# Moving the first gather, one weight split and two idle matmuls around the end of the attention, in a gated cross-attention and mixture-of-experts block on one NeuronCore

## Chip, core and metric

The kernel runs on one NeuronCore of a Trainium2 chip. The metric is the device time of one execution in microseconds. Five engines run side by side, each through its own program in order: TensorE (PE: matmuls), VectorE (DVE), ScalarE (ACT), GpSimd (POOL) and SyncE (SP, which only starts DMA transfers here). They meet only at semaphores, and an instruction that waits holds up everything behind it on its engine.

## What is computed

Input `x` is 4 batches of 512 tokens with 256 features. The reference, cut to what matters:

```python
x = x + tanh(g_xattn) * xattn(ctx, ctx, layernorm(x))      # linear gating, no softmax
# feed-forward block on s = layernorm(x)
q, k, v = s @ Wq + bq, s @ Wk + bk, s @ Wv + bv            # 16 heads of 16
attn = softmax(q @ k.T * 0.25) @ v                         # per head, 512 x 512
r = s + attn @ Wo + bo
xf = layernorm(r) * ln1_g + ln1_b
expert_idx = floor(xf @ router_w + router_b) mod 4         # one expert per token
y = relu(xf @ W1[e] + b1[e]) @ W2[e] + b2[e]               # 256 -> 1024 -> 256, e of the token
out = x + tanh(g_ffn) * (layernorm(xf + y) * ln2_g + ln2_b)
```

## The kernel before

**Attention.** The softmax attention is a pipeline over 256 units `u` (`END` = 256; 64 for each batch, in 4 groups `g` of 16). A unit is one TensorE matmul of 512 scores by 128 keys (`score`) and one exponential on ScalarE (`probabilities`). The row maximum of every score row is found 24 units ahead by a second pass of score matmuls (`score_for_maxima`) and a VectorE reduction of each (`row_maximum`). After the 16 reductions of a group, VectorE negates and transposes them into `mT`. SyncE stores `mT` to `m_dram` and loads it back as two more rows of the stacked queries `QS` (`move_maxima`, semaphores `m_loaded`). The score matmuls of a group wait for that. Every 4 units TensorE also multiplies probabilities by values into the bank `pv` (`weighted_values`, semaphore `pv_done`, 64 in all). After a group, VectorE transposes `pv` (task `av`) and takes reciprocals (`rec`), GpSimd multiplies (`normalised`, tile `an`), and after every second group VectorE transposes back (`aT`). `av` of a group waits for `an` of the group before it.

Side work is placed by tables that give a unit number to each step: `VECTOR`, `GPSIMD`, `QUEUE` and others, read in the loops `for u in range(END + OVER)` of each engine. For the last units they say: GpSimd runs `an` of group 1 of the last batch at u = 228, `ffn_input(2)` at 241, `an` of group 2 at 244 and of group 3 at 260. `ffn_input(2)` is eight elementwise instructions on `t_r`, a store of 512 KB to `tok_dram`, a wait for its landing, and the load of the last residual into `t_r`. VectorE runs `av`, `rec` of group 1 at 226 and 227, `aT` at 230 and the last row maximum right after u = 230; for group 3 `av` stands at 258, `rec` at 259, `aT` at 262.

**First slot.** After the attention, tokens are sorted by expert into slots of 256 rows. The first slot takes tokens of the first batch that belong to expert 0, so that its positions are known early. Its rows are gathered from `tok_dram` by two indirect DMAs on GpSimd (`load_rows`, semaphores `slot_xa`). They are issued at u = `FIRST_GATHER` = 227, behind `routing_constants()` and ahead of `an` of group 1.

**Splits.** The experts' matmuls run on fp32r pairs: a weight `w` becomes `high` (rounded copy) and `low` (w − high). Weight matrices are numbered 2e (W1 of expert e) and 2e + 1 (W2). Matrices 0, 1 and 3 are split by GpSimd during the attention (`SPLITS`). Matrices 2, 4, 5, 6 and 7 (`LATE`) are split behind it: ScalarE makes the high parts (`weights_high`), VectorE the low ones (`split_weights`; matrix 2 in four quarters, `split_quarter`).

**Behind the attention.** TensorE makes the output projection of the last batch in four banks: the products with the first half of `aT`, the residual through an identity matmul (`plus_residual`, which needs the load by `ffn_input(2)`), and after the last `aT` the products with the second half (`last_O`). VectorE takes `bn_stats` of each bank, the router's dots, and a chain of small instructions for the keys, `onehot`, counts, places and the one-hot matrices `lo_hot` and `hi_hot`. TensorE turns those into the list of token numbers (line L1527). Meanwhile TensorE makes the hidden units of the first slot (`up_first`, line L1500), and `keep_busy(2)` puts two matmuls of 512 columns into bank `sc[0]`, whose result nobody reads. Then the second product of the first slot (`down`, line L1549) and the loop over slots follow.

Of the kernel before, what the change touches and what calls it, by code (L numbers as in the profile page):

```python
# [5 lines left out]
fp32 = mybir.dt.float32  # L6
# [3 lines left out]
ALU = mybir.AluOpType  # L10
# [4 lines left out]
def gated_block_kernel(nc, x, ctx, g_xattn, g_ffn, wq, bq, wk, bk, wv, bv, gqw, gkw, wo, bo,  # L15
                       Wq, Bq, Wk, Bk, Wv, Bv, Wo, Bo, router_w, router_b, W1, b1, W2, b2,
                       ln1_g, ln1_b, ln2_g, ln2_b, out):
    B, S, D = x.shape
    H = 16
    DH = D // H  # L20
    E, _, F = W1.shape
    P = 128
# [7 lines left out]
    G = 4  # L30
# [18 lines left out]
    with es:  # L49
# [137 lines left out]
        def sems(names):  # L187
            return [SEMS.setdefault(n, sem(n)) for n in names.split()]
# [20 lines left out]
            "x1_kept x1_held slot_ids slot_free xb_ready slot_out out_stored slot_T slot_xh slot_xT_done")  # L209
        slot_xa = sems("slot_xa0 slot_xa1")  # L210
        hot_done, ids_full, ids_ready = sems("hot_done ids_full ids_ready")
        hid_full, hid_done, hid_split, slot_mv, slot_ve, slot_rstd, z_step, y_full, y_free, w_high, w_split_dve, last_O, xr_done, w_early, xg1_done, x1b_done, early_split, xf_last, first_const, first_step, first_done, first_counts, first_hot, first_full, first_ready = sems(
            "hid_full hid_done hid_split slot_mv slot_ve slot_rstd z_step y_full y_free w_high w_split_dve last_O xr_done w_early xg1_done x1b_done early_split xf_last first_const first_step first_done first_counts first_hot first_full first_ready")

        av_v = av[:, :].rearrange("p (n d) -> p n d", d=32)
        pool_passed, dve_passed = sems("pool_passed dve_passed")
# [230 lines left out]
        def pool_program(pool):  # L447
# [140 lines left out]
            for u in range(END + OVER):  # L588
                for b, what in at(GPSIMD, u):
                    if what[0] == "an":  # L590
                        normalised(b, what[1])
                    if what == "ln0":
                        scale(b)
                    elif what == "bias":
                        bias(b)
                    elif what == "ln1":
                        src_scale(b)
                    elif what == "x1":
                        store_x1(b)
                    elif what == "residual":  # L600
                        residual(b)
                    elif what == "ln2":
                        ffn_scale(b)
                    elif what == "xf":
                        ffn_input(b)
                if u in SPLITS:
                    split_early(*EARLY[SPLITS[u]])
                if u == FIRST_EXPERT - 6:
                    first_constants()
                if u == FIRST_GATHER:  # L610
                    routing_constants()
                    pool.wait_ge(x1_stored, FIRST_BATCHES * 16)
                    pool.wait_ge(xf_stored, FIRST_BATCHES * 16)
                    pool.wait_ge(first_ready, 1)
                    load_rows(slot_x, tok_dram[0:FIRST_BATCHES * S, :], first_ids, slot_xa)
            pool.wait_ge(sc_full, END)
            pool.wait_ge(pv_done, B * 16)
            for a in range(2 * SA):
# [69 lines left out]
        def dve_program(dve):  # L688
# [191 lines left out]
            for u in range(END + OVER):  # L880
                if u + AHEAD < END:
                    row_maximum(u + AHEAD)
                if u == FIRST_EXPERT:
                    first_expert(dve)
                elif u == FIRST_PLACES:
                    first_places(dve)
                elif u == FIRST_PLACED + 1:
                    first_rows(dve)
                elif u == END - 1:
                    dve.wait_ge(sc_full, END - UNITS // 4)  # L890
                    dve.sem_inc(xb_ready, 1)
                    add_bias(dve, 0, 0)
                elif u == END + OVER - 2:
                    x_low(dve, 0)
                for b, tasks in at(VECTOR, u):
                    for task, i in tasks:
                        side_work(task, i, b)
            dve.wait_ge(mv_done[1], B * TT)
            dve.sem_inc(hid_split, 2)
            dve.wait_ge(w2_loaded, W2_LOADS * 16)  # L900
            split_quarter(dve, 0)
            for t in range(TT):
                dve.wait_ge(last_O, t + 1)
                bn[0] += 1
                nc.vector.bn_stats(stats[:, t, :], OUT_BANKS[t][:, 0:D]).then_inc(bn_done, 1)
                if t in (1, 2):
                    split_quarter(dve, t)
            side_work("r", TT, B - 1)
            for t in range(TT):
                side_work("dot", t, B - 1)  # L910
# [218 lines left out]
                yield e, first, end  # L1129
                first = end  # L1130

        LATE = (2, 4, 5, 6, 7)

        def split_weights(eng, ops, done, which):

# [5 lines left out]
        def load_rows(to, dram, at, s):  # L1141
            for a in range(SA):
                nc.gpsimd.indirect_dma_start(to[:, a, :], None, dram, bass.IndirectOffsetOnAxis(ap=at[:, a:a + 1], axis=0)).then_inc(s[a], 16)  # L1143
# [83 lines left out]
        def tail_act(act):  # L1227
# [8 lines left out]
            def weights_high(which):  # L1236
                for w in which:
                    whole, high, low = expert_weights(w)
                    nc.scalar.activation(high, whole, ACT.Identity).then_inc(w_high, 1)
# [13 lines left out]
            x_high(0)  # L1253
            act.wait_ge(w2_loaded, W2_LOADS * 16)
            act.wait_ge(pv_done, B * 16)
            weights_high(LATE[0:2])
            rectify_first(0)
            rectify_first(1)
            act.wait_ge(keys_ready, B)
            for t in range(TT):  # L1260
                act.wait_ge(xg1_done, t + 1)
                nc.scalar.activation(t_r[:, t, :], t_r[:, t, :], ACT.Identity, scale=rstds[:, (B - 1) * TT + t:(B - 1) * TT + t + 1]).then_inc(xr_done, 1)
            weights_high(LATE[2:4])
            rectify_first(2)
            rectify_first(3)
            act.wait_ge(ids_full, 1)
            weights_high(LATE[4:5])
            act.wait_ge(ends_ready, 1)
            x_high(1)
            for e, first, end in expert_slots(act):  # L1270
# [11 lines left out]
        def add_bias(dve, e, n):  # L1282

            for a in range(SA):
                dve.wait_ge(slot_xa[a], n * 16 + 16)
            nc.vector.tensor_tensor(slot_xb[:, :, :], slot_x[:, :, 0:D], b2_bc[:, e:e + 1, :].broadcast_to([P, SA, D]), ALU.add).then_inc(xb_ready, 1)  # L1286

        def split_quarter(dve, part):

            whole, high, low = [t[:, part // 2, part % 2 * 4 * P:(part % 2 + 1) * 4 * P] for t in expert_weights(LATE[0])]  # L1290
            dve.wait_ge(w_high, 1)
            ins = nc.vector.tensor_tensor(low, whole, high.bitcast(fp32), ALU.subtract)
            if part == 3:
                ins.then_inc(w_split_dve, 1)

        def first_link(dve, ins, value):

# [34 lines left out]
        def tail_dve(dve):  # L1332
# [103 lines left out]
                dve.sem_inc(done, n)  # L1436
            split_hidden(0, 0)
            split_hidden(0, 1)
            split_quarter(dve, 3)
            split_hidden(0, 2)  # L1440
            split_weights(dve, nc.vector, w_split_dve, (4,))
            split_hidden(0, 3)
            split_weights(dve, nc.vector, w_split_dve, (5,))
            x_low(dve, 1)
            for e, first, end in expert_slots(dve):
                if e == 0:
                    residual(1)
# [43 lines left out]
        def tail_pe(pe):  # L1491
# [8 lines left out]
                        last = nc.tensor.matmul(first_hid_bank(f), w, slot_xT[:, xp, k, :], start=((k, (xp, wp)) == steps[0]), stop=((k, (xp, wp)) == steps[-1]))  # L1500
                    last.then_inc(hid_full, 1)

            def keep_busy(n):

                for _ in range(n):
                    nc.tensor.matmul(sc[0][:, :], ident[:, :], rows_bc[:, G2:G2 + 2, :].rearrange("p o d -> p (o d)"), start=True, stop=True)

            pe.wait_ge(tok_id, TOK_CONSTS)
            pe.wait_ge(pool_ready, POOL_CONSTS + 2)
            pe.wait_ge(av_done, B * G)  # L1510
# [9 lines left out]
            up_first(2)  # L1520
            up_first(3)
            pe.wait_ge(xg1_done, TT)
            keep_busy(2)
            for t in range(NT):
                if t % 4 == 0:
                    pe.wait_ge(hot_done, (3, 4, 5, 6)[t // 4])
# [97 lines left out]
```

## Time and profile before

| | |
|---|---|
| three runs | 522.32, 525.42, 526.75 us; median 525.42 us |
| profiled execution | 522.09 us, of which the span from first to last instruction is 520.2 us |
| busy share of the span | PE 89%, DVE 74%, ACT 48%, POOL 40% |
| mean granted TensorE clock | 0.947 of 2.4 GHz |
| end of the last `pv` matmul | VectorE's last `av` starts at 360.10 us |
| first `down` matmul of slot 0 | 383.92 us |

The busy shares are averages over stages with different limits. The stretch that the change touches, 338 to 393 us, is read from the timelines of the single engines: each row gives the start, the length, the instruction, and in brackets how long its engine had been idle and what released it. Line numbers are those of the code above.

### The profile page before, as it was taken

Reading aid. Unit: us, or ns where it says so; the run is one execution under the profiler, and the core shown is the slowest. Engines: PE = TensorE matmul, PEld = TensorE weight load, DVE = VectorE, ACT = ScalarE, POOL = GpSimd, SP = SyncE. Lnnn points to the kernel's source line nnn. Section 1 sums busy time; section 2 is a strip of 40 time slices with the busy share of each in tenths; the row PEclk is TensorE's granted clock in tenths of the full one; section 3 lists DMA queues with packets and bytes.
Section 4 is the critical chain, followed back from the end, with each engine's and each line's share of the span. In section 5 each row is a group of like instructions: output and inputs, shape, how many; then the busy total and the mean of one; then the engine's idle time right before and its main releaser. Section 6 shows DMA issues by size and latency. Waiting matters only on the chain. (4 is left out here: it accounts for less than half of the span.)

```text
span 520.2 us, 8403 instructions
## 1 busy us (share of the span) xinstructions
PE 462.3 (89%) x2583; PEld 271.2 (52%) x2583; DVE 386.9 (74%) x858; ACT 249.1 (48%) x499; POOL 206.3 (40%) x286
## 2 busy tenths in 40 slices
PE   3989999999999999999998798969779999999980
PEld 2635453344344345344342233314669899999980
DVE  4654889788778988879979869934987866666661
ACT  2122116656354656344656645648635555555550
POOL 4264304212003512513501553973333666665652
PEclk9999899999998998799999979879969999999995
DMA  8629741662172551235772692012111111112210
GB/s 232 131 88 282 149 89 38 215 207 64 58 161 85 206 200 55 72 103 106 161 238 90 172 198 86 3 45 81 42 40 42 61 60 63 61 54 59 60 60 11
DMA packets 39824, 55.01 MB, mean 106 GB/s; under 512 B 12381, under 2 KB 24171, under 8 KB 39788
## 3 DMA queue, kind: packets, MB, share of 16 engines
q1 hardware_dynamic: 34096, 38.18, 28.0%
q0 software_dynamic: 5200, 15.93, 9.6%
q10 hardware_dynamic: 492, 0.47, 0.3%
q8 instruction: 17, 0.28, 0.2%
q14 instruction: 19, 0.16, 0.1%
HBM read 36.73 MB, written 17.56 MB: 104 GB/s over the span
## 5 line engine op out<-in xcount | busy, mean ns | idle before, releaser
L667 ACT ACTIVATE probs<-sc 128x512 f32<-128x512 f32 x232 | 128.4, 596 | 143.4 <-PE sc L1000 141.3
L813 DVE TENSOR_REDUCE mx<-amax 128x1 f32<-128x512 f32 x256 | 166.0, 677 | 40.1 <-PE amax L988 40.0
L1000 PE MATMUL sc<-QS,KS 50*128 50x512 f32 x232 | 93.1, 477 | 15.9 <-DMA QS<-m_dram 8.2
L988 PE MATMUL amax<-KS,QS 48*128 48x512 f32 x256 | 102.8, 481 | 3.4 <-DVE mx L813 2.8
L1000 PEld LDWEIGHTS sc<-QS,KS 50*128 50x128 f32 x232 | 37.3, 194 | 104.1 <-ACT probs L667 50.3
L988 PEld LDWEIGHTS amax<-KS,QS 48*128 48x128 f32 x256 | 40.9, 191 | 20.1 <-DVE mx L813 13.6
L1549 PE MATMUL amax<-W_hi,hid_hi 128*128 128x256 f32 x160 | 47.5, 297 | 4.0 <-ACT hid_hi L1246 3.0
L1549 PE MATMUL amax<-W_hi,hid_lo 128*128 128x256 f32 x160 | 46.3, 289 | 0.0
L1549 PE MATMUL amax<-W_lo,hid_hi 128*128 128x256 f32 x160 | 46.3, 289 | 0.0
L586 POOL TENSOR_TENSOR an<-av,rec 128x256 f32<-128x256 f32 x16 | 10.2, 639 | 88.0 <-DVE rec L802 87.9
L1012 PE MATMUL pv<-probs,V1b 128*32 128x512 f32 x256 | 39.9, 700 | 1.3 <-ACT probs L667 0.9
L1397 DVE TENSOR_TENSOR hid_lo<-t_a,hid_hi 128x512 fp32r<-128x512 f32 x40 | 28.9, 727 | 12.4 <-ACT hid_hi L1246 12.2
L460 POOL TENSOR_SCALAR var_eps<-mv 128x4 f32<-128x4 f32 x12 | 2.7, 228 | 87.3 <-DVE mv L698 87.3
L1168 POOL DMA_INDIRECT out_dram<-slot_z,ids_now x20 | 25.3, 1263 | 26.5 <-DVE slot_z L1433 23.5
L1012 PE MATMUL pv<-probs,V1a 128*32 128x512 f32 x256 | 34.7, 614 | 0.0
L1549 PEld LDWEIGHTS amax<-W_hi,hid_hi 128*128 128x128 f32 x160 | 31.6, 198 | 4.5 <-ACT hid_hi L1246 3.1
L1245 ACT ACTIVATE t_a<-sc,b_col 128x256 f32<-128x256 f32 x36 | 17.4, 484 | 32.3 <-PE sc L1539 32.3
L1549 PEld LDWEIGHTS amax<-W_hi,hid_lo 128*128 128x128 f32 x160 | 31.7, 198 | 0.0
L1549 PEld LDWEIGHTS amax<-W_lo,hid_hi 128*128 128x128 f32 x160 | 31.7, 198 | 0.0
L1143 POOL DMA_INDIRECT slot_x<-tok_dram,load_next_ids x18 | 19.5, 1083 | 23.2 <-DVE slot_xb L1286 19.2
L1539 PE MATMUL sc<-slot_xT,W_hi 128*128 128x256 f32 x144 | 27.1, 283 | 0.0
L926 PE MATMUL side<-xcT,w_first 128*128 128x512 f32 x44 | 25.4, 689 | 0.0
(307 smaller groups left out, 927.7 us busy)
## 6 DMA issues: line engine op xcount, KB each, us to landing
qk_dram<-HL SPq DMA_DIRECT2D x16, 512.0 KB, 4.4
QS<-qk_dram SPq DMA_DIRECT2D x90, 64.0 KB, 2.9
KS<-qk_dram SPq DMA_DIRECT2D x90, 64.0 KB, 2.9
W_sb<-in_L_ffn_W SPq DMA_DIRECT2D x8, 512.0 KB, 4.0
xc<-in_x SPq DMA_DIRECT2D x4, 512.0 KB, 3.6
xc<-in_ctx SPq DMA_DIRECT2D x4, 512.0 KB, 4.5
tok_dram<-xc POOLq DMA_DIRECT2D x4, 512.0 KB, 3.6
res_dram<-t_a POOLq DMA_DIRECT2D x4, 512.0 KB, 4.6
```

Source lines behind the costliest of these rows:

```text
L667: nc.scalar.activation(probs[:, n % 8, c * 512:(c + 1) * 512], score_bank(u)[:, :], ACT.Exp, scale=SCALE).then_inc(exp_done, 1)
L813: nc.vector.reduce_max(mx[:, to:to + 1], amax[m % 3][:, :], AX.X).then_inc(max_done, 1)
L926: last = nc.tensor.matmul(bank[:, :], w[:, k, c * P:(c + 1) * P], src[:, k, :], start=(k == 0), stop=(k == KD - 1))
L988: nc.tensor.matmul(amax[m % 3][:, :], QS[rows, pair, chunk * P:(chunk + 1) * P], KS[rows, pair, :], start=True, stop=True).then_inc(A_full, 1)
L1000: nc.tensor.matmul(score_bank(u)[:, :], KS[rows, pair, kc * P:(kc + 1) * P], QS[rows, pair, :], start=True, stop=True).then_inc(sc_full, 1)
L1012: last = nc.tensor.matmul(pv[32 * hh:32 * hh + 32, :], V1[b % 2][:, kc, 8 * c + pair, :], probs[:, (2 * r + hh // 2) % 8, c * 512:(c + 1) ...
L1143: nc.gpsimd.indirect_dma_start(to[:, a, :], None, dram, bass.IndirectOffsetOnAxis(ap=at[:, a:a + 1], axis=0)).then_inc(s[a], 16)
L1168: nc.gpsimd.indirect_dma_start(out_rows, bass.IndirectOffsetOnAxis(ap=ids_now[:, a:a + 1], axis=0), slot_z[:, a, :], None, bounds_check=NT ...
L1245: nc.scalar.activation(hid[:, q % 2, f % 2, :], bank, ACT.Relu, bias=bias)
L1397: nc.vector.tensor_tensor(low, hid[:, q % 2, :, :], high.bitcast(fp32), ALU.subtract).then_inc(hid_split, 1)
L1539: last = nc.tensor.matmul(hid_bank[f % 4], w, slot_xT[:, xp, k, :], start=((k, (xp, wp)) == steps[0]), stop=((k, (xp, wp)) == steps[-1]))
L1549: last = nc.tensor.matmul(amax[a][:, 0:D], (hid_hi, hid_lo)[xp][:, f, a * P:(a + 1) * P], w, start=(f == 0 and (xp, wp) == PARTS[0]), stop ...
```

## The change

1. The first slot's gather moves on GpSimd from u = 227 to u = 240, and waits there for the last load of maxima into `QS` as well.
2. The high part of matrix 2 is made by GpSimd at u = 253 instead of by ScalarE behind the attention. VectorE makes the low part in one instruction at u = `END` + 1 = 257, ahead of `av` of group 3, instead of in four quarters behind it. A wait of VectorE for `w2_loaded` goes too.
3. `keep_busy(2)` is removed.
4. In VectorE's tail the low part of slot 1's inputs (`x_low(dve, 1)`) is made before the split of matrix 5 instead of after it.

```diff
                 if u == FIRST_GATHER:
                     routing_constants()
+                if u == FIRST_GATHER + 13:
+                    pool.wait_ge(m_loaded[(B * G - 1) % 2], 32 * (B * G // 2))
                     pool.wait_ge(x1_stored, FIRST_BATCHES * 16)
                     pool.wait_ge(xf_stored, FIRST_BATCHES * 16)
                     pool.wait_ge(first_ready, 1)
                     load_rows(slot_x, tok_dram[0:FIRST_BATCHES * S, :], first_ids, slot_xa)
+                if u == FIRST_GATHER + 26:
+                    whole, high, low = expert_weights(2)
+                    pool.wait_ge(pv_done, B * 16 - 3)
+                    pool.wait_ge(w2_loaded, W2_LOADS * 16)
+                    nc.gpsimd.tensor_copy(high, whole).then_inc(w2_high, 1)
...
+                elif u == END + 1:
+                    split_second_expert(dve)
                 elif u == END + OVER - 2:
                     x_low(dve, 0)
...
-            dve.wait_ge(w2_loaded, W2_LOADS * 16)
-            split_quarter(dve, 0)
             for t in range(TT):
                 dve.wait_ge(last_O, t + 1)
                 bn[0] += 1
                 nc.vector.bn_stats(stats[:, t, :], OUT_BANKS[t][:, 0:D]).then_inc(bn_done, 1)
-                if t in (1, 2):
-                    split_quarter(dve, t)
...
-        LATE = (2, 4, 5, 6, 7)
+        LATE = (4, 5, 6, 7)
...
+        def split_second_expert(dve):
+
+            whole, high, low = expert_weights(2)
+            dve.wait_ge(w2_high, 1)
+            nc.vector.tensor_tensor(low, whole, high.bitcast(fp32), ALU.subtract).then_inc(w_split_dve, 1)
...
             split_hidden(0, 1)
-            split_quarter(dve, 3)
             split_hidden(0, 2)
             split_weights(dve, nc.vector, w_split_dve, (4,))
             split_hidden(0, 3)
+            x_low(dve, 1)
             split_weights(dve, nc.vector, w_split_dve, (5,))
-            x_low(dve, 1)
...
             pe.wait_ge(xg1_done, TT)
-            keep_busy(2)
```

## Rows read from the trace of the kernel before

**Rows 1.** Timeline of VectorE, 336 to 345 us: start, length, instruction, idle before.

```profile
...
336.80 0.23 DVE L802 RECIPROCAL rec<-av 128x16 f32<-128x16 f32 x1
...
341.80 0.71 DVE L805 STREAM_TRANSPOSE aT<-an 128x512 f32<-128x512 f32 x1 [3.04 <-POOL an L586]
...
343.54 0.21 DVE L822 STREAM_TRANSPOSE mT<-mneg 128x32 f32<-128x32 f32 x1
```
**Rows 2.** Timeline of GpSimd, 336 to 362 us.

```profile
...
337.85 0.29 POOL L580 TENSOR_SCALAR_AFFINE_SELECT before<-before 128x128 f32<-128x128 f32 x1
338.70 1.13 POOL L1143 DMA_INDIRECT slot_x<-tok_dram,first_ids  x1 [0.56 <-issue]
340.13 0.97 POOL L1143 DMA_INDIRECT slot_x<-tok_dram,first_ids  x1 [0.30 <-issue]
341.12 0.65 POOL L586 TENSOR_TENSOR an<-av,rec 128x256 f32<-128x256 f32 x1
344.13 2.96 POOL L519 TENSOR_TENSOR t_r<-t_r,rows_bc 128x256 f32<-128x256 f32 x4 [2.36 <-DVE t_r L795]
...
353.72 0.78 POOL L507 DMA_DIRECT2D t_r<-res_dram  x1 [2.75 <-DMA tok_dram<-t_r]
354.52 0.64 POOL L586 TENSOR_TENSOR an<-av,rec 128x256 f32<-128x256 f32 x1
```
**Rows 3.** Tile slot_x, 336 to 356 us: the first gather's landing.

```profile
...
DMA to landing us min/median/max: 3.4/3.4/3.4
```
**Rows 4.** Timeline of TensorE, 342 to 380 us.

```profile
...
343.11 1.06 PE L1012 MATMUL pv<-probs,V1b 128*32 128x512 f32 x8
348.45 0.74 PE L1000 MATMUL sc<-QS,KS 50*128 50x512 f32 x2 [4.28 <-DMA QS<-m_dram]
...
362.65 1.08 PE L1091 MATMUL sc<-w_second,aT 128*128 128x256 f32 x4
...
364.86 0.59 PE L1091 MATMUL side<-w_second,aT 128*128 128x256 f32 x2
...
373.79 1.88 PE L1506 MATMUL sc<-rows_bc,ident 128*128 128x512 f32 x4
377.94 3.00 PE L1527 MATMUL pv<-hi_hot,W_hi 128*128 128x28 f32 x16 [2.27 <-DVE hi_hot L1386]
```
**Rows 5.** Groups of GpSimd instructions, 326 to 337 us: count, busy us, mean ns.

```profile
...
L552 POOL CAST W_hi<-xcT 128x1024 fp32r<-128x1024 f32 x2 | 2.1, 1034 | 0.0
```
**Rows 6.** Source line L1139: VectorE residues of 2048 columns, ns min/median/max.

```profile
...
L1139 DVE TENSOR_TENSOR W_lo<-W_sb,W_hi x2: 2305/2498/2691, 385.0 to 397.1; 128x2048 fp32r<-128x2048 f32 x2
```
**Rows 7.** Timeline of VectorE, 360 to 396 us.

```profile
...
360.10 0.72 DVE L799 STREAM_TRANSPOSE av<-pv 128x512 f32<-128x512 f32 x1 [6.92 <-PE pv L1012]
...
365.96 0.42 DVE L905 BATCH_NORM_STATS2 stats<-side 128x6 f32<-128x256 f32 x1
...
370.08 0.22 DVE L1355 TENSOR_TENSOR onehot<-r_int,expert_id 128x64 f32<-128x64 int32 x1
...
383.90 1.14 DVE L1397 TENSOR_TENSOR hid_lo<-t_a,hid_hi 128x512 fp32r<-128x512 f32 x1 [0.46 <-ACT hid_hi L1246]
...
390.79 0.68 DVE L1280 TENSOR_TENSOR slot_xT<-side,slot_xT 128x512 fp32r<-128x512 f32 x1
392.96 0.42 DVE L1404 TENSOR_TENSOR slot_y<-amax,slot_xb 128x256 f32<-128x256 f32 x1 [1.49 <-PE amax L1549]
...
395.26 0.69 DVE L1397 TENSOR_TENSOR hid_lo<-t_a,hid_hi 128x512 fp32r<-128x512 f32 x1 [0.63 <-ACT hid_hi L1246]
```
**Rows 8.** Busy time by stretch; PEclk is TensorE's granted clock, 1.00 is 2.4 GHz.

```profile
...
349.00:351.50 2.50, 2.50 (x14) 0.30 (x10) 0.00 (x0) 2.07 (x4) 1.68 (x3) 0.50 0.00 0
352.00:355.00 3.00, 2.97 (x18) 1.01 (x15) 1.14 (x3) 2.82 (x6) 1.26 (x2) 1.00 0.27 111
384.00:389.00 5.00, 5.00 (x24) 5.00 (x24) 5.00 (x4) 3.13 (x5) 2.79 (x4) 0.50 0.35 102
```
**Rows 9.** The same view, matmuls of line L1500 (first slot's up products) alone.

```profile
...
365.00:369.00 4.00, 3.11 (x24) 2.93 (x24) 1.00 0.03 4
```

More of the change, by code:

```diff
@@ L211, in gated_block_kernel @@
         hot_done, ids_full, ids_ready = sems("hot_done ids_full ids_ready")
-        hid_full, hid_done, hid_split, slot_mv, slot_ve, slot_rstd, z_step, y_full, y_free, w_high, w_split_dve, last_O, xr_done, w_early, xg1_done, x1b_done, early_split, xf_last, first_const, first_step, first_done, first_counts, first_hot, first_full, first_ready = sems(
-            "hid_full hid_done hid_split slot_mv slot_ve slot_rstd z_step y_full y_free w_high w_split_dve last_O xr_done w_early xg1_done x1b_done early_split xf_last first_const first_step first_done first_counts first_hot first_full first_ready")
+        hid_full, hid_done, hid_split, slot_mv, slot_ve, slot_rstd, z_step, y_full, y_free, w_high, w_split_dve, last_O, xr_done, w_early, xg1_done, x1b_done, early_split, xf_last, w2_high, first_const, first_step, first_done, first_counts, first_hot, first_full, first_ready = sems(
+            "hid_full hid_done hid_split slot_mv slot_ve slot_rstd z_step y_full y_free w_high w_split_dve last_O xr_done w_early xg1_done x1b_done early_split xf_last w2_high first_const first_step first_done first_counts first_hot first_full first_ready")
         av_v = av[:, :].rearrange("p (n d) -> p n d", d=32)
@@ L1255, in tail_act @@
             act.wait_ge(pv_done, B * 16)
-            weights_high(LATE[0:2])
+            weights_high(LATE[0:1])
             rectify_first(0)
@@ L1262, in tail_act @@
                 nc.scalar.activation(t_r[:, t, :], t_r[:, t, :], ACT.Identity, scale=rstds[:, (B - 1) * TT + t:(B - 1) * TT + t + 1]).then_inc(xr_done, 1)
-            weights_high(LATE[2:4])
+            weights_high(LATE[1:3])
             rectify_first(2)
@@ L1266, in tail_act @@
             act.wait_ge(ids_full, 1)
-            weights_high(LATE[4:5])
+            weights_high(LATE[3:4])
             act.wait_ge(ends_ready, 1)
@@ L1286, in add_bias @@
             nc.vector.tensor_tensor(slot_xb[:, :, :], slot_x[:, :, 0:D], b2_bc[:, e:e + 1, :].broadcast_to([P, SA, D]), ALU.add).then_inc(xb_ready, 1)
[L1288 to L1294, printed above, removed]
+        def split_second_expert(dve):
+            whole, high, low = expert_weights(2)
+            dve.wait_ge(w2_high, 1)
+            nc.vector.tensor_tensor(low, whole, high.bitcast(fp32), ALU.subtract).then_inc(w_split_dve, 1)
         def first_link(dve, ins, value):
@@ L1501, in up_first @@
                     last.then_inc(hid_full, 1)
-            def keep_busy(n):
-                for _ in range(n):
-                    nc.tensor.matmul(sc[0][:, :], ident[:, :], rows_bc[:, G2:G2 + 2, :].rearrange("p o d -> p (o d)"), start=True, stop=True)
             pe.wait_ge(tok_id, TOK_CONSTS)
```

## Prediction

> **What bounds the kernel now.** I read the page first: TensorE is the busiest engine, but its share is a mean over stages, so I went on to the chain of waits and the timelines of the stretch that the change touches, 336 to 396 us. They show three hand-overs.
>
> First, the last maxima. `rec` of group 1 is done at 337.03 [rows 1], but GpSimd is busy with constants until 338.14, then issues the gather, and makes `an` only at 341.12 [rows 2]. VectorE therefore waits 3.04 us with `aT`, and the last row maximum stands behind it, so `mT` comes at 343.54 [rows 1]. It takes the trip through DRAM, and TensorE gets its scores going at 348.45 after 4.28 us idle [rows 4]. So what the gather costs is GpSimd's issue time in front of `an`. It isn't DMA traffic beside the maxima: its second half, issued at 340.13, has landed after 3.4 us [rows 3], at 343.5, just as `mT` starts.
>
> Second, the end of the attention: VectorE's last `av` starts at 360.10, released by TensorE's `pv` [rows 7]. GpSimd had finished `an` of group 2 at 355.16 [rows 2], so it had 4.9 us in hand.
>
> Third, from the last `aT` to the first `down`: the output projection on TensorE (362.65 to 365.30 for the second half of its products [rows 4]), then statistics and the small routing instructions on VectorE. Behind 393 us the loop over slots is not touched.
>
> **The change part by part.** The sum goes against the profiled execution's 522.09 us.
>
> *Gather out of the way of `an`.* `an` of group 1 can start at 338.2 in place of 341.12 [rows 2]: 2.9 us. `aT`, the last maximum and `mT` follow on VectorE, which had no other work in its 3.04 us [rows 1]. The maxima land at 348.45 − 2.9 = 345.5. From 348.45 to `av` at 360.10 are 11.65 us, so the last `pv` would be done at 357.2. It could be earlier still: the clock was at half (1.2 GHz) from 349.0 to 351.5 and full again from 352 [rows 8], and TensorE would now wait only 1.3 us and may keep 2.4 GHz; 3.5 us at half are 1.75 us lost, so 355.4 at best.
>
> *Gather at u = 240.* This is the step that I think decides. GpSimd now waits for the maxima to land, 345.5, and behind that wait are queued the gather, `ffn_input(2)` (u = 241), the store of 512 KB, the wait for its landing, the load of the residual, `an` of group 2 (244), the new copy (253) and `an` of group 3 (260). The gather with its sequencing takes 341.10 − 338.14 = 2.96 us [rows 2]; at least the 2.40 us from 338.70 on. So `ffn_input` starts at 345.5 + 3.0 = 348.5, not at 344.13. It and its DMAs take 354.52 − 344.13 = 10.4 us [rows 2], then `an` 0.65: done at 359.5, where it was 355.16. The gather itself lands about 350.9; TensorE's transposes of it come when the scores of group 3 are half done, so they may wait up to a microsecond, inside the slack that follows.
>
> *The copy on GpSimd.* No row shows 2048 columns. Two copies of 1024 at 1.03 us each [rows 5] give 2.1 us; at least one such copy (1.0) if the rest were free, at most these 2.1 and the half microsecond of issue that the gather shows [rows 2]. I take 2.1, the nearest row doubled. Done at 361.6. Its own waits (`pv_done` 61, weights loaded) are long past.
>
> *The split on VectorE.* 2048 columns take 2.31 to 2.69 us [rows 6]; I take 2.3, since GpSimd does nothing then. It waits for the copy, and behind it on VectorE stands the last `av`, then `rec`, `an`, `aT` and the projection. So `av` starts at 361.6 + 2.3 = 363.9, not at 360.10: +3.8 us (with the lower bounds of gather and copy +2.1, with the upper ones +4.7). The page "GPSIMD Engine Reference" of the Trainium skill (section "Key points") says that GpSimd shares its SBUF interfaces with VectorE, with contention for VectorE instructions with two SBUF inputs, as this split is. By that the 2.69 us instance would be the shared one, and a split beside GpSimd work would make the sum 0.4 larger; here GpSimd waits for `rec`, so it does not enter.
>
> *Quarters away.* Three quarters go from the statistics. The last `bn_stats` started at 365.96 [rows 7], behind a quarter, while the projection's last matmuls had ended at about 365.45 [rows 4]: −0.45. The fourth quarter is worth nothing: the next instruction, at 383.90, waited 0.46 us for ScalarE after it [rows 7]. On ScalarE a copy of 2048 columns goes from ahead of `rectify_first(0)`, which waits for TensorE: nothing.
>
> *TensorE's clock in the projection.* With `av` at 363.9 the second half of the projection starts at 362.65 + 3.8 = 366.45. Before it TensorE has only the first half (done near 359) and two residual products that wait for the load, which is now issued only at 353.72 + 4.4 = 358.1. Rows show what such a stretch does: after the idle 4.28 us the granted clock went to half (1.2 GHz) and came back 3.5 us into the work [rows 4, 8]; after the sparse stretch behind 378 it was still at half at 389, 5.1 us into dense work that began at 383.9 [rows 8]. The projection's 2.65 us at full clock become 4.4 us if the clock is back after 3.5 us, and 5.3 us if it is not: +1.8 to +2.65. If the clock never fell: 0. I take +2.0. The first slot's up products behind it take 3.1 us [rows 9] and have 370.08 − 366.38 + 0.9 = 4.6 us until `onehot`, so they can lose 1.5 us unseen.
>
> The Trainium skill ("TensorE: Matmul & The Clock Gate", section "Why this matters for your kernels") advises against idle gaps between bursts, because TensorE then falls back to the slower clock. This trace agrees, with the 0.50 above. The rule speaks against this change twice: here, and where the two idle-bank matmuls go.
>
> *No `keep_busy`.* Its matmuls end at 375.67, and TensorE then waits 2.27 us for `hi_hot` anyway [rows 4]: it is not on the path. What it does is to keep the clock. Without it the fall comes earlier, and the list of tokens (3.0 us [rows 4]) runs at half from its start. Its matmuls have 28 columns and are spaced 3.0 / 16 = 0.19 us apart; at worst a clock that halves adds a sixth to that. Bound: 0 to +0.5 us. The `down` matmuls ran at half at their start before as well [rows 8], and the clock may come back up to a microsecond sooner or later: −0.5 to +0.5. I take +0.1 for both.
>
> *`x_low(1)` ahead of split 5.* It no longer waits for the split, but ScalarE's high part comes only just before 390.79 [rows 7], so it gains nothing. The split moves back 0.65 us and makes `slot_y` start at 393.6, where it was 392.96; the next step, at 395.26, had waited 0.63 us for ScalarE [rows 7] and takes that up. The second gather is issued a little later: 0 to +0.5, I take +0.1.
>
> *Sum:* 3.8 − 0.45 + 2.0 + 0.1 + 0.1 = +5.55, say +5.4, as some of the gather's 0.56 us of issue should pass during its new wait. On 522.1 that is 527.5. This profile is the lowest of four executions (522.09, 522.32, 525.42, 526.75); their middle is 523.9, and a median of new runs should come to 523.9 + 5.4 = 529.3. I say 529.5.
>
> **Rivals.**
>
> *Clock kept.* The same chain on GpSimd, but TensorE's clock is full in the projection: +3.4, 527.3. For it: the first half and the residual products lie in the gap. Against: the falls shown above came with no longer gaps.
>
> *Deeper fall.* The clock stays at half through the projection (+2.65) and the up products too: 3.1 us become 6.2, 1.6 more than their room, so `onehot`'s counts are late. 3.8 − 0.45 + 2.65 + 1.6 + 0.4 = +8.0: 531.9.
>
> *Faster: the attention ends early and nothing else is late.* This is what happens if GpSimd's chain fits in the shadow. The last `av` then starts at 357.2 to 355.4, and the quarters save 0.45: −3.4 to −5.2, about −4.2, 519.7. It decides at the time at which the split ends: by 357.2 for the full gain, by 360.5 to break even. For it: the idle 3.04 us of VectorE are real, and GpSimd had 4.9 us in hand. Against: gather (3.0, behind a wait of 1.4 us more), copy (2.1) and split (2.3) ask for 8.8 us, while the end that they must meet comes 2.9 us sooner.
>
> *Even.* The chain is late, but with the lower bounds of gather and copy and no fall of the clock: +2.1 − 0.45, or, with half of the store's wait of 2.75 us [rows 2] gone as well, +0.3. About +1: 524.9.
>
> **How the numbers follow.** Forecast 0.45, clock kept 0.17, deeper fall 0.13, even 0.16, faster 0.09. The range of 8 in 10 takes in forecast, clock kept, and most of even and deeper fall, with the spread of the four executions: 523.5 to 533. A change of 1% (5.25 us on 525.42) is about what a measurement tells from no change, and my forecast lies close to that line: slower by over 1% takes nearly half of the forecast's cases, all of "deeper fall" and a little of "clock kept": 0.38; faster by over 1% is most of "faster": 0.07; the rest 0.55.
>
> **What the new profile would show.** If I'm right: `an` of group 1 near 338.2 and `mT` near 340.6; TensorE's wait for the maxima 1.3 us; `t_r` multiplications of `ffn_input(2)` from 348.5; `an` of group 2 done near 359.5; the 2048-column cast behind it, and the last `av` released by VectorE's own split near 363.9, with `pv` long done; granted clock 0.50 in the projection. The prediction is wrong if the last `av` is released by TensorE again; its size is wrong if the cast of 2048 columns is far from 2.1 us or the projection runs at full clock.

## The result and the profile after

The changed kernel takes 533.73 us in the median of 4 runs (530.71 to 539.94), beside 523.87 us for the kernel before (522.01 to 526.75). The ratio is 1.0149, 95% interval 1.009 to 1.0209: it is slower by 4.7 to 10.9 us. One of the four runs (539.94 us) fell into a slower state of the core and is left out of the ratio; the other three have a median of 530.98 us. The profiled execution took 530.98 us with a span of 529.2, which is 9.0 us more than the 520.2 before. Of these, 3.5 us lie ahead of `rec` of group 1 (340.28 us against 336.80), where nothing has been changed yet.

Engine shares and the granted clock in 40 slices, from the page of the changed kernel; the shares hardly move, so the loss is mostly waiting:

```profile
...
PE 464.4 (88%) x2579; PEld 272.2 (51%) x2579; DVE 386.2 (73%) x855; ACT 247.2 (47%) x498; POOL 208.5 (39%) x287
...
PEclk9999999998998998998999988788869999999995
```

The timeline of GpSimd answers to [rows 2]:

```profile
...
338.80 0.29 POOL L580 TENSOR_SCALAR_AFFINE_SELECT before<-before 128x128 f32<-128x128 f32 x1
340.60 0.62 POOL L586 TENSOR_TENSOR an<-av,rec 128x256 f32<-128x256 f32 x1 [1.51 <-DVE rec L809]
349.21 1.13 POOL L1148 DMA_INDIRECT slot_x<-tok_dram,first_ids  x1 [7.99 <-DMA QS<-m_dram]
350.64 0.97 POOL L1148 DMA_INDIRECT slot_x<-tok_dram,first_ids  x1 [0.30 <-issue]
351.63 2.80 POOL L519 TENSOR_TENSOR t_r<-t_r,rows_bc 128x256 f32<-128x256 f32 x4
...
361.57 0.78 POOL L507 DMA_DIRECT2D t_r<-res_dram  x1 [2.75 <-DMA tok_dram<-t_r]
362.36 0.64 POOL L586 TENSOR_TENSOR an<-av,rec 128x256 f32<-128x256 f32 x1
362.93 1.90 POOL L622 CAST W_hi<-W_sb 128x2048 fp32r<-128x2048 f32 x1
```

`an` of group 1 is now ahead of the gather, but it starts at 340.60, 1.5 us after GpSimd was free at 339.09. Then GpSimd stands still for 7.99 us until the maxima are in `QS`, issues the gather, and starts `ffn_input(2)` at 351.63. `an` of group 2 comes at 362.36, and the cast of 2048 columns behind it takes 1.90 us.

The timeline of VectorE answers to [rows 1, 7]:

```profile
...
340.28 0.23 DVE L809 RECIPROCAL rec<-av 128x16 f32<-128x16 f32 x1
...
343.89 0.21 DVE L829 STREAM_TRANSPOSE mT<-mneg 128x32 f32<-128x32 f32 x1
...
364.86 2.29 DVE L1297 TENSOR_TENSOR W_lo<-W_sb,W_hi 128x2048 fp32r<-128x2048 f32 x1 [9.14 <-POOL W_hi L622]
367.07 0.71 DVE L806 STREAM_TRANSPOSE av<-pv 128x512 f32<-128x512 f32 x1
...
374.46 0.43 DVE L912 BATCH_NORM_STATS2 stats<-side 128x6 f32<-128x256 f32 x1 [0.64 <-PE side L1096]
```

The split (L1297) waits 9.14 us for that cast, and the last `av` has no wait of its own: it starts when the split ends, at 367.07. Its data had long been there, as the timeline of TensorE shows (it answers to [rows 4]):

```profile
...
348.97 0.50 PE L1005 MATMUL sc<-QS,KS 50*128 50x512 f32 x2 [2.30 <-DMA QS<-m_dram]
...
360.05 1.13 PE L1096 MATMUL sc<-w_second,aT 128*128 128x256 f32 x4
...
365.66 1.13 PE L1090 MATMUL sc<-t_r,ident 128*128 128x256 f32 x4 [3.62 <-DMA t_r<-res_dram]
369.57 2.08 PE L1096 MATMUL sc<-w_second,aT 128*128 128x256 f32 x4 [2.78 <-DVE aT L812]
...
373.83 0.59 PE L1096 MATMUL side<-w_second,aT 128*128 128x256 f32 x2
...
386.52 3.04 PE L1523 MATMUL pv<-hi_hot,W_hi 128*128 128x28 f32 x16 [4.07 <-DVE hi_hot L1389]
```

TensorE begins the output projection at 360.05, which is when the last `pv` is done, 7 us ahead of `av`. It then stands still 3.62 us for the residual and 2.78 us for the last `aT`. Its second pass runs from 369.57 to 374.26 (the last two instructions start at 373.83), 4.69 us, where it took 2.65. The view by stretch (busy time of each engine, then TensorE's granted clock, DMA share and GB/s) shows why; it answers to [rows 8]:

```profile
...
366.90:373.40 6.50, 3.83 (x9) 3.12 (x10) 3.26 (x8) 0.00 (x0) 3.37 (x6) 0.50 0.01 1
374.00:376.00 2.00, 2.00 (x17) 1.95 (x17) 1.37 (x9) 0.00 (x0) 0.52 (x2) 1.00 0.06 8
```

The clock is at half (0.50, which is 1.2 GHz) until 373.4 and full from 374.0.

So that different executions can be compared, I cut each profile at events of its own. The table gives the lengths in us, read from the timelines: A from `rec` of group 1 to the last `mT` (what the gather in front of `an` costs), B from that `mT` to the last `av`, C from there to the end of the last `bn_stats`, D from `onehot` to the first use of the token list, E from the first `down` matmul of slot 0 to slot 1's transposes, F from there to the end.

| profile | A | B | C | D | E | F |
|---|---|---|---|---|---|---|
| before | 6.74 | 16.56 | 6.28 | 10.91 | 5.29 | 130.99 |
| before, again (e5) | 3.62 | 15.63 | 6.29 | 10.31 | 5.29 | 130.68 |
| changed | 3.61 | 23.18 | 7.82 | 11.00 | 5.17 | 131.49 |
| changed, again (e1) | 3.72 | 23.09 | 7.27 | 11.37 | 4.76 | 130.40 |
| gather only (e2) | 3.61 | 19.37 | 8.73 | 10.31 | 4.94 | 130.78 |
| split only (e3) | 3.61 | 16.09 | 5.83 | 10.30 | 4.94 | 128.93 |
| split only, again (e10) | 4.17 | 16.34 | 5.83 | 10.30 | 4.63 | 130.16 |
| gather behind `an`, no wait (e4) | 3.79 | 15.83 | 5.83 | 11.14 | 5.05 | 131.40 |
| changed, idle-bank matmuls in the gap (e6) | 3.72 | 23.14 | 5.82 | 11.54 | 5.16 | 130.65 |
| changed, split behind `aT` (e7) | 3.61 | 19.56 | 8.53 | 11.54 | 4.40 | 130.84 |
| gather in the store's wait (e8) | 3.61 | 16.20 | 5.81 | 11.54 | 5.28 | 131.18 |
| no idle-bank matmuls only (e9) | 3.61 | 15.56 | 6.29 | 11.15 | 5.03 | 130.59 |
| e8 with idle-bank matmuls (e11) | 3.62 | 16.22 | 5.82 | 10.32 | 4.92 | 131.73 |
| split only, more idle-bank matmuls (e12) | 4.23 | 15.73 | 5.82 | 10.31 | 2.97 | 131.79 |

From the changed kernel's two profiles against the two of before: B +7.0, C +1.3, D +0.6, A −1.5, E −0.3, F +0.1. That is +7.2 us, and the runs say 1.49% of 523.87, +7.8.

### The profile page after: what moved, and what is told of

It is laid out like the page before. It is cut to its first block and busy times, and to the rows that moved or that the text cites. A ratio compares the mean times of both kernels' runs of the same rounds, so it can differ in the third digit from the quotient of the medians.

```text
span 529.2 us, 8394 instructions
## 1 busy us (share of the span) xinstructions
PE 464.4 (88%) x2579; PEld 272.2 (51%) x2579; DVE 386.2 (73%) x855; ACT 247.2 (47%) x498; POOL 208.5 (39%) x287
## 5 line engine op out<-in xcount | busy, mean ns | idle before, releaser
L1400 DVE TENSOR_TENSOR hid_lo<-t_a,hid_hi 128x512 fp32r<-128x512 f32 x40 | 28.9, 727 | 12.5 <-ACT hid_hi L1251 12.2
L1017 PE MATMUL pv<-probs,V1a 128*32 128x512 f32 x256 | 35.9, 633 | 0.0
L1148 POOL DMA_INDIRECT slot_x<-tok_dram,load_next_ids x18 | 21.2, 1177 | 23.4 <-DVE slot_xb L1291 19.5
L1250 ACT ACTIVATE t_a<-amax,b_col 128x256 f32<-128x256 f32 x26 | 12.6, 484 | 27.0 <-PE amax L1502 14.0
```

The lines of the kernel that those rows point to most:

```text
L1017: last = nc.tensor.matmul(pv[32 * hh:32 * hh + 32, :], V1[b % 2][:, kc, 8 * c + pair, :], probs[:, (2 * r + hh // 2) % 8, c * 512:(c + 1) ...
L1250: nc.scalar.activation(hid[:, q % 2, f % 2, :], bank, ACT.Relu, bias=bias)
L1400: nc.vector.tensor_tensor(low, hid[:, q % 2, :, :], high.bitcast(fp32), ALU.subtract).then_inc(hid_split, 1)
```

## Experiments

**e1, the changed kernel again.** No edit.

> The changed kernel once more, for a second profile. In its first profile the clock was at half for longer between 326 and 336 us, ahead of everything that the change moves, and rec of group 1 came 3.5 us later than in the kernel before. Theory (chance): that offset is not there or has another size now, while the steps from rec of group 1 on keep theirs: an of group 2 done some 19 us after mT, then cast 1.9, split 2.3, last av; the projection at half clock for part of its length. Rival (the change causes the offset): rec of group 1 is again 3 us or more later than in the kernel before. Ratio near 1.01 to 1.015 in both.

Measured: 537.39 us in the median beside 526.01, ratio 1.0215 (1.0126 to 1.0303). B and C repeat: 23.09 and 7.27. `rec` of group 1 came at 340.06, 3.3 us later than in the first profile of before, so for the moment the rival on the offset stood. The ratio is above the 1.01 to 1.015 that I expected; its interval (+6.6 to +15.9 us) and that of the first result (+4.7 to +10.9) both hold the +7.2 us of the stages.

**e2, only the gather moved.** The gather's part of the diff alone:

```diff
+                if u == FIRST_GATHER + 13:
+                    pool.wait_ge(m_loaded[(B * G - 1) % 2], 32 * (B * G // 2))
                     pool.wait_ge(x1_stored, FIRST_BATCHES * 16)
...
                     load_rows(slot_x, tok_dram[0:FIRST_BATCHES * S, :], first_ids, slot_xa)
```

> Only the gather is moved and waits for the maxima; splits, the two idle-bank matmuls and x_low as before. Theory (only gather, cast and split in one row are too long): mT 2.9 us earlier, an of group 2 done about 4.2 us later than before, near the end of pv; the last av between 1 us earlier and 1 us later than before, total -1 to +2 us. Rival (the gather's move alone costs what the whole change costs): +5 us or more, last av released by an.

Measured: ratio 1.004 (0.9981 to 1.0099). VectorE's last `av` in this run:

```profile
...
363.30 0.72 DVE L801 STREAM_TRANSPOSE av<-pv 128x512 f32<-128x512 f32 x1 [8.09 <-POOL an L586]
```

It is released by GpSimd's `an`, after 8.09 us idle. B is 19.37, 2.8 to 3.7 us more than before: I had put `an` of group 2 near the end of `pv`, but it is about 1.8 us behind. C is 8.73, 2.4 us more than before. TensorE's timeline shows why:

```profile
...
366.02 1.99 PE L1087 MATMUL sc<-t_r,ident 128*128 128x256 f32 x4 [2.63 <-DMA t_r<-res_dram]
367.80 1.90 PE L1093 MATMUL sc<-w_second,aT 128*128 128x256 f32 x4
```

The load of the residual stands in GpSimd's queue behind the same wait. It lands at 366.02, 2.72 us behind the start of `av`, and the two residual products take 1.78 us at a granted clock of 0.54, where they took 0.86 before (361.79 to 362.65). The second pass then takes 3.46 us (367.80 to 371.26) in place of 2.65. So the late load costs about 1.0 us here and the clock about 1.7.

The ratio puts the total 2.1 us above the kernel before, with an interval from −1 to +5.2 us. That is at the upper end of what I expected, and its upper bound reaches the rival's +5. The rival's other sign, a last `av` released by `an`, came true. So the gather's move alone does a part of the damage: of the 7 us in B it makes 3.3.

**e3 and e10, only the split moved.** Gather, idle-bank matmuls and `x_low` as before:

```diff
+                if u == FIRST_GATHER + 26:
+                    whole, high, low = expert_weights(2)
+                    pool.wait_ge(pv_done, B * 16 - 3)
+                    pool.wait_ge(w2_loaded, W2_LOADS * 16)
+                    nc.gpsimd.tensor_copy(high, whole).then_inc(w2_high, 1)
...
+                elif u == END + 1:
+                    split_second_expert(dve)
```

> Only the split of matrix 2 is moved (cast on GpSimd at u = 253, low part on VectorE ahead of the last av); gather, idle-bank matmuls and x_low as before. Theory: GpSimd has 4.9 us in hand, the cast takes 1.9 and the split 2.3, so the split ends just before pv: last av where it was, released by TensorE or late by under 0.5 us; bn_stats 0.45 us sooner; total -0.5 us, within 1 us of the kernel before. Rival (the split ahead of av costs its own length wherever it stands): last av 2 us or more later, total +2 us or more.

> The kernel with only the split of matrix 2 moved, once more, beside the two that follow. Theory: last av released by TensorE or late by under 0.3 us, mT to last av 15.6 to 16.6 us, last av to the end of the statistics 5.8 us; total 0.5 us below the kernel before. Rival (its first total, 0.997 of the kernel before, holds more than the 0.45 us of the statistics): 2 us or more below.

Measured: 0.997 (0.9923 to 1.0016) and 1.000 (0.9953 to 1.0047). VectorE in e10:

```profile
...
362.78 2.29 DVE L1295 TENSOR_TENSOR W_lo<-W_sb,W_hi 128x2048 fp32r<-128x2048 f32 x1 [4.13 <-POOL W_hi L620]
365.63 0.72 DVE L804 STREAM_TRANSPOSE av<-pv 128x512 f32<-128x512 f32 x1 [0.55 <-PE pv L1015]
```

The split ends at 365.07, and `av` still waits 0.55 us for TensorE's `pv`. So the same cast and the same split cost nothing in these two profiles, where GpSimd is not late, and C falls from 6.28 to 5.83, the 0.45 us of the three quarters. The whole of it is too small for the runs.

**e4, the whole change, gather directly behind `an` of group 1, no wait for the maxima.**

```diff
-                if u == FIRST_GATHER + 13:
-                    pool.wait_ge(m_loaded[(B * G - 1) % 2], 32 * (B * G // 2))
+                if u == FIRST_GATHER + 2:
```

> The whole change, but the gather stands directly behind an of group 1 and does not wait for the maxima to land. Theory (what helps is to have an ahead of the gather, what harms is the wait in front of ffn_input): mT 2.9 us earlier in its group, ffn_input starts right behind the gather, an of group 2 done 2 us earlier than before, split done about when pv is; last av 2.5 to 4 us earlier against rec of group 1 than before; total 3 to 5 us below the kernel before. Rival (the gather's transfers beside those of the maxima slow them, which is what the wait is for): the maxima take over 6 us from mT to the first score in place of 4.9, and the total is at most 1 us below the kernel before.

Measured: 529.02 us in the median of 4 runs (521.67 to 533.23) beside 526.01; too few to give a ratio. B is 15.83 in place of 23.18. This edit takes away the wait and the place at u = 240 together; either way, what makes B long is a gather that cannot be issued before the maxima have landed and has `ffn_input(2)` behind it. The maxima took 5.43 us to the first score. The rival asked for over 6, but e8 took 5.73 with no gather near, so the transfers' length varies by itself, and no collision is shown. The rival's other sign, a total at most 1 us below the kernel before, did come. The gain of 3 to 5 us did not: A had nothing to give, as the next run explains.

**e5, the kernel before again.** No edit.

> The kernel before once more, for a second profile. All stretches are read from the last mT on, since TensorE's clock ahead of it differs from run to run. Theory: mT to the last av 16 to 16.6 us, last av to the end of the statistics 5.8 to 6.3, mT to the end of the run 176.7 less up to 3 (later stages vary too). What is open: whether rec of group 1 is again finished before GpSimd is through with its constants (then an waits for the gather, 6.7 us from rec to mT) or after it (then about 3.6 to 3.8 and nothing to gain from moving the gather).

Measured: one run, 531.23 us. GpSimd, and below it VectorE, around the gather of this run, to be read beside [rows 1, 2]:

```profile
...
347.99 0.29 POOL L580 TENSOR_SCALAR_AFFINE_SELECT before<-before 128x128 f32<-128x128 f32 x1
348.85 1.13 POOL L1143 DMA_INDIRECT slot_x<-tok_dram,first_ids  x1 [0.56 <-issue]
350.28 0.97 POOL L1143 DMA_INDIRECT slot_x<-tok_dram,first_ids  x1 [0.30 <-issue]
351.27 0.64 POOL L586 TENSOR_TENSOR an<-av,rec 128x256 f32<-128x256 f32 x1
```

```profile
...
350.95 0.23 DVE L802 RECIPROCAL rec<-av 128x16 f32<-128x16 f32 x1
...
354.57 0.21 DVE L822 STREAM_TRANSPOSE mT<-mneg 128x32 f32<-128x32 f32 x1
```

`rec` ends at 351.18, when the gather's issue (to 351.25) is just over. `an` starts at once, and A is 3.62, not 6.74. Of six profiles with the gather in front of `an`, A is 6.74, 3.62, 3.61, 4.17, 3.61 and 4.23: in five of them `rec` comes late enough to hide most or all of the gather. Over all 14 profiles `rec` is done before GpSimd's constants in three (before, e1 and e6, by 1.1 us each). This also answers the offset of e1: `rec` of group 1 is at 336.80 in one profile of the same kernel and at 350.95 in the other, ahead of anything that the change touches. The offset is not the change's doing.

**e6, the changed kernel with seven idle-bank matmuls in the projection's gap.** Their result is read by nobody:

```diff
+            def idle_bank(n):
+
+                for _ in range(n):
+                    nc.tensor.matmul(amax[0][:, :], ident[:, :], rows_bc[:, G2:G2 + 2, :].rearrange("p o d -> p (o d)"), start=True, stop=True)
...
+                if k == 1:
+                    idle_bank(3)
                 pe.wait_ge(aT_done, (B - 1) * 2 + k + 1)
...
                 if k == 0:
+                    idle_bank(4)
                     pe.wait_ge(r_loaded, B * 16)
```

> The changed kernel with seven more matmuls of 512 columns into an idle bank: four behind the first half of the output projection, three ahead of the wait for the last aT. Their result is read by nobody. Theory (the projection is slow because the clock fell in the gap): granted clock 1.00 there, last av to the end of the statistics 5.8 us in place of 7.3 to 7.8; mT to last av stays at 23.1; total 1.5 to 2 us below the changed kernel. Rival (it is something else, such as the residual that arrives late): still 7.3 us or more, or longer by the added matmuls.

Measured: ratio 1.012 (1.0073 to 1.0167). TensorE's timeline of the gap; L1095 are the added matmuls, and the profile has two records for each of them (x8 for four, x6 for three):

```profile
...
359.88 3.60 PE L1095 MATMUL amax<-rows_bc,ident 128*128 128x512 f32 x8
...
364.18 2.74 PE L1095 MATMUL amax<-rows_bc,ident 128*128 128x512 f32 x6
366.76 1.06 PE L1103 MATMUL sc<-w_second,aT 128*128 128x256 f32 x4
```

By stretch:

```profile
...
366.70:369.40 2.70, 2.70 (x14) 2.39 (x14) 1.30 (x3) 0.00 (x0) 1.93 (x4) 1.00 0.06 9
```

The clock is full, the second pass takes 366.76 to 369.38, 2.62 us, and C is 5.82 with B unchanged at 23.14. So the stretch of C over 5.82 in the changed kernel, 2.0 us in its first profile and 1.5 in its second, is the clock. Whether the total is 1.5 to 2 us below the changed kernel, as expected, the runs can't tell: the two intervals (1.0073 to 1.0167, and 1.009 to 1.0209) overlap.

**e7, the changed kernel with the split behind the last `aT`.**

```diff
-                elif u == END + 1:
-                    split_second_expert(dve)
...
             split_hidden(0, 1)
+            split_second_expert(dve)
             split_hidden(0, 2)
```

> The changed kernel, but VectorE makes the low part of matrix 2 behind the last aT, between the first slot's residues, as the fourth quarter was; gather with its wait and GpSimd's cast stay. Theory (GpSimd's late an of group 2, then cast and split stand in front of the last av one after the other): mT to the last av 19.3 us, which is when an of group 2 is done, in place of 23.1. But an of group 3 stands behind the cast on GpSimd, so aT comes some 1 us later than the av suggests. Mean gain against the changed kernel 2 to 3 us, less up to 1.6 if the 2.3 us of split then delay the first slot's residues. Rival (only the cast or only the wait counts): 23 us again.

Measured: ratio 1.0042 (0.9997 to 1.0088). B is 19.56, 3.6 us less: `av` follows `an` of group 2 directly. C is 8.53, for the two reasons of e2: the residual lands at 366.44, 2.69 us behind the start of `av` (about 1.0 us), and the clock is at half for its products and the first part of the second pass (about 1.7 us). The rival is out. `an` of group 2 came 0.35 us later in this run (19.46 us behind `mT` in place of 19.11); the cast's 1.9 and the split's 2.2 us are gone from B. The total is about 5.6 us below that of the changed kernel by the ratios (1.0042 against 1.0149), where I expected 2 to 3; the stages show B −3.6 and C +1.0, so the rest may be scatter.

**e8, the gather inside `ffn_input(2)`, in the wait for the store.** The wait for the maxima is kept; the transposes stand at unit 252:

```diff
                 pool.dma_start(token_rows(xf_dram, b), t_r[:, :, :]).then_inc(xf_stored, 16)
+                if b == B - 2:
+                    pool.wait_ge(m_loaded[(B * G - 1) % 2], 32 * (B * G // 2))
...
+                    load_rows(slot_x, tok_dram[0:FIRST_BATCHES * S, :], first_ids, slot_xa)
```

> The changed kernel with the gather, its wait for the maxima included, moved into ffn_input(2), between the store to tok_dram and the wait for its landing, where GpSimd is idle 2.75 us; TensorE's transposes of it at unit 252. Theory (what harms is what stands behind the wait, not the wait): ffn_input starts 0.6 us behind mT, an of group 2 is done 11.6 us behind mT, the last av 15 to 16.1 us behind it in place of 23.1, no delay of the maxima (4.9 us to the first score); total some 7.5 us below the changed kernel and 0 to 2 us below the kernel before. Rival (the gather that late holds up TensorE's transposes): last av 17.5 us or more behind mT, released by TensorE.

Measured: ratio 1.004 (0.9998 to 1.0081). GpSimd's timeline:

```profile
...
356.47 0.85 POOL L524 DMA_DIRECT2D tok_dram<-t_r  x1 [0.30 <-POOL t_r L522]
357.62 1.08 POOL L1148 DMA_INDIRECT slot_x<-tok_dram,first_ids  x1 [0.31 <-issue]
359.01 0.97 POOL L1148 DMA_INDIRECT slot_x<-tok_dram,first_ids  x1 [0.30 <-issue]
360.07 0.79 POOL L507 DMA_DIRECT2D t_r<-res_dram  x1
```

The maxima landed before that. TensorE's first score that needs them:

```profile
...
355.57 0.50 PE L1005 MATMUL sc<-QS,KS 50*128 50x512 f32 x2 [2.15 <-DMA QS<-m_dram]
```

So when GpSimd reaches the wait for the maxima, they have been there for 1.7 us or more, and the wait costs nothing. The gather fills the idle time of the store, and the load of the residual (L507) starts with no wait. B is 16.20. The total is still not below the kernel before, where I expected 0 to 2 us; D is 11.54.

**e9, only the idle-bank matmuls removed.**

```diff
             pe.wait_ge(xg1_done, TT)
-            keep_busy(2)
```

> Only the two idle-bank matmuls are removed from the kernel before. In the profiles so far, onehot to the finished token list took 10.3 to 10.9 us with them (4 profiles) and 11.0 to 11.5 us without them (6 profiles). Theory (they keep TensorE's clock while the list is made): 11.0 to 11.5 us again, total +0.5 to +1.2 us. Rival (another part of the change makes the difference, or chance): 10.3 to 10.9 us.

Measured: ratio 1.0101, with an interval (0.9997 to 1.0205) that just holds no change, so the case rests on the stage. The token list on TensorE here, and in e10 with the idle-bank matmuls (L1506):

```profile
...
383.02 3.18 PE L1521 MATMUL pv<-hi_hot,W_hi 128*128 128x28 f32 x16 [2.57 <-DVE hi_hot L1386]
```

```profile
...
378.87 1.88 PE L1506 MATMUL sc<-rows_bc,ident 128*128 128x512 f32 x4
383.01 2.42 PE L1527 MATMUL pv<-hi_hot,W_hi 128*128 128x28 f32 x16 [2.27 <-DVE hi_hot L1387]
```

3.18 us against 2.42. D is 11.15 here. Over all profiles D is 10.30 to 10.91 with them (7 profiles) and 11.00 to 11.54 without (7 profiles), with no overlap. The part costs 1.1 us between the medians, 10.31 and 11.37.

**e11, e8 with the idle-bank matmuls put back.** e8's diff and the two lines above kept.

> The gather inside the store's wait, as in the run in_store, with the two idle-bank matmuls put back. Theory: mT to last av 15.6 to 16.3 us, onehot to the token list 10.3 to 10.9 us in place of 11.5; total 0 to 2 us below the kernel before, depending on how often an would have waited for the gather (3.1 us in one of three profiles that have it in front). Rival (moving the gather gains nothing, as rec of group 1 usually comes later than the gather is issued): within 0.5 us of the run split_again.

Measured: ratio 0.999 (0.993 to 1.0049), medians 524.3 and 528.37. D is back at 10.32. It is level with e10 (524.25), so moving the gather, done without harm, gains nothing that the runs can tell.

**e12, e10 with five more idle-bank matmuls.**

```diff
-            keep_busy(2)
+            keep_busy(4)
...
             last.then_inc(ids_full, 1)
+            keep_busy(3)
```

> The split moved as in split_again, and five more matmuls of 512 columns into the idle bank: two more ahead of the token list and three behind it, where TensorE waits 2.9 us for the first down product. Their result is read by nobody. Theory (the first slot's second product starts at half clock because of these gaps): onehot to the list 10.3 us, list to down 2.9 us, first down matmul to slot 1's transposes 3.0 us in place of 4.4 to 5.3; total 2 us below split_again. Rival (the clock stays up only with denser work, or the added matmuls delay the down product): 4.4 us or more again, or list to down over 3.2 us; total the same or higher.

Measured: ratio 1.0023 (0.9945 to 1.0101), median 524.58. The view by stretch in the first `down`, and TensorE's next wait:

```profile
...
387.00:391.00 4.00, 3.70 (x26) 2.97 (x25) 2.98 (x2) 4.00 (x8) 2.31 (x3) 1.00 0.49 131
```

```profile
...
395.72 0.49 PE L1540 MATMUL sc<-slot_xT,W_hi 128*128 128x256 f32 x2 [1.19 <-DVE slot_xT L1283]
```

The mechanism holds: the clock is full and E is 2.97, not 4.4 to 5.3. But the total is not the 2 us lower that I expected. TensorE now waits 1.19 us for `x_low` of slot 1, which stands behind the split of matrix 5. From slot 1's transposes to the `down` of slot 1 it takes 12.2 us (391.01 to 403.23) where e10 has 10.7 (393.04 to 403.78), so 1.5 of the 1.7 us are given back at once. Here the change's fourth part, `x_low` first, may have something to gain. That combination was not tried.

## Why the prediction was right, and where its size was off

**The chain on GpSimd: right, to 0.2 us, some of it by luck.** From `mT` (340.6) to the last `av` (363.9) I had 23.3 us; the two profiles have 23.18 and 23.09. Each link is found: from `mT` to the gather 349.21 − 343.89 = 5.3 (I took 4.9), gather to `ffn_input` 351.63 − 349.21 = 2.4 (3.0 with its sequencing), from there to `an` 10.7 (10.4), cast 1.90 (2.1), split 2.29 (2.3). The misses of 0.2 to 0.6 us cancel. The upper bound of +4.7 needs the split's 2.69 us as well; gather and copy alone give +4.3. The last `av` is released by VectorE's own split with `pv` long done, as written. e8 shows that the order on GpSimd is the cause, and e3 and e10 that cast and split are free without it. Of the 7 us in B about 3.3 are the gather's place (e2) and 3.6 the cast and split behind it (e7). What I did not see is that the residual's load, late by the same queue, can hold TensorE too; it does in e2 and e7, and in the changed kernel the last `aT` comes later still.

**The clock in the projection: right.** I took +2.0 for the second pass; it is 4.69 − 2.65 = +2.0 in the first profile and 4.14 − 2.65 = +1.5 in e1, and e6 takes it away. The quarters' −0.45 is found in e3.

**The gather out of the way of `an`: mis-sized.** This is the term that is furthest off. I took −2.9 us, which is what the one profile of before gives, as if it were a property of the kernel. Over six profiles with the gather in front, A exceeds 3.61 by 3.1, 0, 0, 0.6, 0 and 0.6, 0.7 on average, from few profiles and mostly from one. When `rec` comes goes with TensorE's granted clock: in the three stretches of 5 us ahead of it the clock was 0.79, 0.87 and 1.00 in the first profile of before, and 0.50 in all three in e5. So some 2 us that I set against the loss were mostly not there.

**`keep_busy`: mis-sized.** I took +0.1 for its part and 0 to +0.5 as its bound for the token list. The profiles show about +1.1. I took the list's 3.0 us [rows 4] for its time at full clock. In that profile the granted clock was 0.92 until 379.5 and 0.50 from there, inside the list; in the six other profiles with idle-bank matmuls the list takes 2.42 us, and without them 3.04 to 3.57. That is up to 47% more, not the sixth that I reckoned as the worst.

**`x_low`:** nothing to see in E and F, as forecast.

**The sum.** With 0.7 for the gather in place of 2.9 and 1.1 for the idle-bank matmuls in place of 0.1, my +5.4 becomes +8.6, beside +7.8 measured (+4.7 to +10.9). The median of all four runs, 533.73, lies just above my upper end of 533; the ratio on the base of 523.87, which was as I had assumed, gives 531.7, inside it. The case "slower by over 1%" had 0.38, less than it should: the terms I was sure of (the chain and the clock) were all losses, and the one gain rested on a single execution. Of the rivals, "faster" and "even" are out; "deeper fall" did not come, the clock was full for the up products (1.00 from 374.0).

## What to carry to other kernels

A wait inside an in-order queue delays everything queued behind it, unless the event is past when the queue gets there (e8). Before moving a transfer behind an event, list everything on that engine between the new place and the next thing someone else needs; an idle stretch that the queue already has (here the 2.75 us of a store's landing) takes the same transfer for nothing. A gain that comes from closing a gap of a few microseconds should be read in more than one execution, since the gap may be open only in some. And matmuls into an idle bank ahead of a stretch of small ones can be worth their place; when they gain time, look at once for the wait that is next.

## What the runs showed of the hardware

TensorE's granted clock stays at half for a long time while its records show it busy throughout. In e4, by stretch (busy time of PE, PEld, DVE, ACT, POOL, then the clock):

```profile
...
326.00:331.00 5.00, 5.00 (x16) 1.71 (x16) 4.96 (x13) 2.17 (x4) 4.86 (x6) 0.50 0.00 2
...
336.00:341.00 5.00, 5.00 (x22) 2.27 (x19) 3.06 (x5) 2.67 (x6) 4.92 (x4) 0.50 0.00 2
...
346.00:351.00 5.00, 5.00 (x23) 1.14 (x21) 4.90 (x11) 2.40 (x6) 3.67 (x5) 0.50 0.41 113
353.00:358.00 5.00, 4.21 (x32) 1.19 (x24) 1.59 (x3) 4.55 (x10) 3.08 (x5) 1.00 0.23 93
```

From 326 to 351 us TensorE is busy 5.00 of every 5 us and yet at 0.50, with score matmuls of 48 and 50 rows and `pv` matmuls of 32 columns; from 353 to 358 it is at 1.00, with score and `pv` matmuls still. Where such stretches fall differs between executions of the same kernel: `rec` of group 1 came at 336.80 us in the first profile of before [rows 1] and at 350.95 in e5. That is 14.2 us, more than the change is worth, and it is why the stages above are measured from events of their own. What sets the clock back to full in one execution and not in another stays open.
